# Reordered weight splits, statistics and value tiles at the start of an attention stage

**Trace summary.** How to read it: one execution, slowest core, us unless ns; L and a number is a source line. 1 busy time by engine, 2 the same in 40 slices (tenths; PEclk the granted TensorE clock), 3 DMA queues, 4 the chain that set the end, 5 groups by cost and what they waited for, 6 DMA issues and landing times.

```text
span 1092.8 us, 15358 instructions
## 1 busy us (share of the span) xinstructions
PE 1016.9 (93%) x5573; PEld 754.4 (69%) x5573; DVE 634.2 (58%) x1058; ACT 456.0 (42%) x1058; POOL 305.8 (28%) x421
## 2 busy tenths in 40 slices
PE   4889999999999877996799999999999999999997
PEld 2655666666666435763488888888888888888886
DVE  5677976887676673556344444444443444444588
ACT  3378898888888864655211111111111111111100
POOL 1447756767665741553400000000000000000000
PEclk9899999999999967998799999999999999999999
DMA  8101121120130104531410010100101001000042
GB/s 319 62 1 49 49 94 54 50 87 11 60 114 23 49 10 165 203 134 40 136 57 20 1 39 20 39 20 1 39 20 39 20 0 40 20 1 0 12 160 79
DMA packets 29779, 63.83 MB, mean 58 GB/s; under 512 B 1852, under 2 KB 6272, under 8 KB 28168
## 3 DMA queue, kind: packets, MB, share of 16 engines
q1 hardware_dynamic: 26888, 56.53, 14.6%
q10 hardware_dynamic: 2688, 6.29, 1.5%
q0 software_dynamic: 128, 0.03, 0.0%
HBM read 46.06 MB, written 16.79 MB: 58 GB/s over the span
## 4 chain that ended last, share of the span: by engine, by line
PE 49%; DVE 1%; issue 0%; DVEq 0%
PE bank L1486 32%; PE bank L1504 15%; PE bank L959 1%; PE bank L967 1%; PE bank L964 1%; DVE last_y L1603 1%; DVE acc L1607 0%; DVE acc L1589 0%; DVE act_f L1559 0%; DVE acc L1592 0%; DVE pair_x_hi L1565 0%; DVEq L1606 0%; DVE pair_x_lo L1567 0%; DVEq L1547 0%; DVEq L1557 0%
## 5 line engine op out<-in xcount | busy, mean ns | idle before, releaser
L806 DVE TENSOR_REDUCE neg_max<-bank 128x1 f32<-128x512 f32 x256 | 158.7, 681 | 71.7 <-PE bank L430 71.7
L608 ACT ACTIVATE probs<-bank,neg_max 128x512 f32<-128x512 f32 x256 | 174.2, 694 | 20.5 <-DVE neg_max L806 19.7
L1559 DVE SCALAR_TENSOR_TENSOR act_f<-bank,ffn_scale,act_f 128x512 f32<-128x512 f32 x64 | 48.0, 750 | 227.9 <-PE bank L1486 227.9
L1537 ACT ACTIVATE act_f<-bank,ffn_scale 128x512 f32<-128x512 f32 x64 | 44.1, 689 | 324.3 <-PE bank L1486 324.3
L454 PEld LDWEIGHTS bank<-ident,probs 128*128 128x128 f32 x640 | 79.4, 148 | 82.5 <-issue 56.9
L588 ACT ACTIVATE probs_t<-bank 128x128 f32<-128x128 f32 (+3 forms) x256 | 106.2, 443 | 53.1 <-PE bank L454 52.0
L454 PE MATMUL bank<-ident,probs 128*128 128x128 f32 x640 | 113.6, 294 | 11.6 <-ACT probs_t L588 8.9
L905 POOL TENSOR_SCALAR_AFFINE_SELECT probs_t<-probs_t 128x128 f32<-128x128 f32 x256 | 82.8, 328 | 122.4 <-ACT probs_t L588 120.8
L1578 DVE TENSOR_TENSOR acc<-bank,acc 128x512 f32<-128x512 f32 x112 | 77.2, 689 | 53.6 <-PE bank L1504 53.5
L1504 PE MATMUL bank<-wdn_hi,pair_x_hi 128*128 128x512 f32 x256 | 102.8, 401 | 2.2 <-DVE last_y L1603 2.2
L1486 PE MATMUL bank<-h_hi,wug_hi 128*128 128x512 f32 x256 | 101.1, 395 | 1.8 <-DVEq L1547 1.8
(11 more groups left out here) (201 smaller groups left out, 1790.1 us busy)
## 6 DMA issues: line engine op xcount, KB each, us to landing
wdn<-in_L_ffn_W_down SPq DMA_DIRECT2D x4, 1024.0 KB, 4.8
tile_b<-in_L_wmod SPq DMA_DIRECT2D x4, 1024.0 KB, 5.4
attn_d<-attn_out SPq DMA_DIRECT2D x16, 256.0 KB, 2.0
wd_d<-wdn SPq DMA_DIRECT2D x4, 1024.0 KB, 4.0
xs<-in_L_attn_x SPq DMA_DIRECT2D x4, 1024.0 KB, 6.7
x_d<-xs SPq DMA_DIRECT2D x16, 256.0 KB, 3.2
raw_dn<-wd_d SPq DMA_DIRECT2D x8, 512.0 KB, 3.2
raw_ug<-in_L_ffn_W_up SPq DMA_DIRECT2D x8, 512.0 KB, 3.5
```

The source lines that it names most:

```text
L608: nc.scalar.activation(probs[:, u % HG, :], s_bank[u % HG][:], ACT.Exp, bias=neg_max[:, m % 2, u:u + 1], accum_out=row_sum[:, m % 2, u:u + ...
L806: nc.vector.tensor_reduce(neg_max[:, m % 2, u:u + 1], s_bank[h][:], AX.X, ALU.max, negate=True).then_inc(s["neg_max_done"], 1)
L1537: nc.scalar.activation(act_f[:, ib % 2, :], g_bank[ib % 2][:], ACT.Silu, scale=fs[:, 1, e * EB + ib:e * EB + ib + 1]).then_inc(s["silu_don ...
L1559: nc.vector.scalar_tensor_tensor(out=f, in0=u_bank[ib % 2][:], scalar=fs[:, 0, e * EB + ib:e * EB + ib + 1], in1=f, op0=ALU.mult, op1=ALU. ...
```

**Starting point.**

| what | value |
|---|---|
| median of 3 runs | 1094.01 us (1093.73 to 1094.31) |
| profiled execution | 1094.55 us, its span 1092.8 us |
| TensorE busy (matmul) | 1016.9 us, 93% of the span |
| VectorE, ScalarE, GpSimd busy | 634.2, 456.0, 305.8 us |
| TensorE busy from 40 to 50, 50 to 60, 60 to 70, 70 to 80, 80 to 90 us | 10.00, 8.58, 8.59, 9.35, 8.76 us |
| granted TensorE clock in the same five | 0.81, 1.00, 1.00, 0.83, 1.00 |
| TensorE busy from 130 to 260 us | 125.55 of 130 us |

**Task.**

```python
h = _layernorm(x, axis=-1) * (1 + ca) + sa
# _L0_attn_ref(h, ...)
q = (x @ Wq + bq).reshape(Bsz, Tl, NH, HS).transpose(0, 2, 1, 3)
k = (x @ Wk + bk).reshape(Bsz, Tl, NH, HS).transpose(0, 2, 1, 3)
v = (x @ Wv + bv).reshape(Bsz, Tl, NH, HS).transpose(0, 2, 1, 3)
q = apply_rope(q)
k = apply_rope(k)
attn = jnp.einsum('bhqd,bhkd->bhqk', q, k) * scale
attn = jax.nn.softmax(attn, axis=-1)
attn = attn * tril[None, None, :, :]
out = jnp.einsum('bhqk,bhkd->bhqd', attn, v)
...
x = x + ga * _L0_attn_ref(h, ...)
h = _layernorm(x, axis=-1) * (1 + cb) + sb
x = x + gb * _L0_ffn_ref(h, ...)
```

**Patch.** Ahead of the first group, the split of the value weights is moved forward: on ScalarE its high part comes before the evacuation of q and k of group 0, on VectorE its low part before the rotary work of k. The rotary addition of k of group 0 goes from GpSimd to VectorE. In group 0, the projection of k of group 1 changes places with value tile 1, its evacuation on ScalarE moves from round 2 to round 1, and VectorE adds the value bias of tile 0 after, no longer before, the rotary work and the statistics of batch 1, and that of tile 1 in round 1. The preparation of constants for later stages moves from group 0 to group 5. In round 0 of each group but the first, the transposition of the last head's probabilities of the round before is issued ahead of the first three passes of the projection and no longer after them.

```diff
@@ projections(m, q)
             if m == 0:
-                return ((("v", 0, 0, 12), ("v", 1, 0, 12)), (("k", 1, 0, 12), ("v", 2, 0, 12)),
+                return ((("v", 0, 0, 12), ("k", 1, 0, 12)), (("v", 1, 0, 12), ("v", 2, 0, 12)),
                         (("v", 3, 0, 12),), (("q", 2, 0, 12),))[q]
@@ project(kind, m, lo, hi), TensorE
-                    elif (kind, m) == ("k", 1):
-                        pe.wait_ge(s["v_free"], 2)
                     elif kind == "k" and m:
                         pe.wait_ge(s["qk_free"], qk_freed("q", m))
                     elif (kind, m) == ("v", 1):
-                        pe.wait_ge(s["qk_free"], qk_freed("q", 1))
+                        pe.wait_ge(s["qk_free"], qk_freed("k", 1))
+                    elif (kind, m) == ("v", 3):
+                        pe.wait_ge(s["v_free"], 2)
                     elif (kind, m) == ("v", 2):
                         pe.wait_ge(s["v_free"], 1)
@@ rounds, TensorE
                     work = projections(m, q)
+                    if u0 and q == 0:
+                        probs_transposes(u0 - 1)
                     if work:
                         kind, i, lo, hi = work[0]
                         begun = min(hi, lo + 3)
                         project(kind, i, lo, begun)
-                    if u0:
+                    if q:
                         probs_transposes(u0 - 1)
                     if work and begun < hi:
                         project(kind, i, begun, hi)
@@ ScalarE
             evac_norm(0, 3)
+            split_hi(2)
             act.wait_ge(s["bias_scaled"], 1)
             evac_qk(0, 0)
             evac_qk(0, 1)
-            split_hi(2)
...
-                    if q == 2 and m < M - 1:
+                    if q == (2 if m else 1) and m < M - 1:
                         evac_qk(m + 1, 1)
@@ VectorE
             rope_swap(0, 0)
             rope_sin(0, 0)
+            split_lo(2)
             rope_swap(0, 1)
             rope_sin(0, 1)
-            split_lo(2)
+            dve.wait_ge(s["sin_done"], 2)
+            dve.wait_ge(s["cos_done"], 2)
+            dve.wait_ge(s["rotated"], 1)
+            nc.vector.tensor_tensor(qk_rot[:, 0, 1, :], qk_rot[:, 0, 1, :], qk_swap[:, 1, :], ALU.add).then_inc(s["rotated"], 1)
...
                     if q == 0:
                         if m:
                             inverse(m - 1)
-                        else:
-                            add_v_bias(0)
                         if m < M - 1:
                             rope_swap(m + 1, 0)
                             rope_sin(m + 1, 0)
                         if m == 0:
-                            add_v_bias(1)
                             for tt in range(NT):
                                 norm_stats(1, tt)
                             norm_aggregate(1)
+                            add_v_bias(0)
                     if q == 1:
                         if m == 0:
+                            add_v_bias(1)
                             normalize(1)
                             add_v_bias(2)
...
+                        if m == G + 1:
+                            constants()
...
                         if m == 0:
                             split_norm(1, 0)
-                            constants()
@@ GpSimd
             for which in range(2):
                 rope_cos(0, which)
-                rope_add(0, which)
+                if which == 0:
+                    rope_add(0, which)
```

**Predicted.** TensorE was taken as the limit in attention (125.6 of 130 us busy) and in the feed-forward stage after it. Gains of 1.6 + 0.9 + 1.3 = 3.8 us gave 1090.2 us, range 1086.8 to 1093.4 us.

**Outcome.** Run time went down by 0.92%.

The changed kernel takes 1083.96 us (median of 4 runs, 1082.37 to 1084.60) against 1093.87 us: ratio 0.9908, 95% interval 0.9891 to 0.9925, so 8 to 12 us faster. The forecast was 1090.2 us with a range down to 1086.8; the direction was right and the size too small by more than half.

A forecast was written before the change was run, and what follows sets the result against it.

The forecast's parts named there:

- The transposition, taken as neutral: Transposition moved in 15 groups: counted as neutral, since TensorE's waits around it sum to 18.3 us over all rounds.
- The way to slower that the forecast feared: Moved transposition finds its bank not yet evacuated: 15 groups times 0.69 us, less 3.8 us, gives 1100.6 us; slower 0.08.
- The start, 1.6 us forecast: Ahead of the first scores: with the split moved ahead, VectorE's rotary addition ends near 36.2 instead of 37.82, 1.6 us gained.
- The clock after the first wait, 1.3 us forecast: After the 3.3 us gap: reduced clock costs about 2.8 us; half the gap may spare it, half counted, 1.3 us.
- The second round, 0.9 us forecast: Second round: value tile 1 later and statistics in the gap, normalization ends about 1 us sooner, 0.9 us gained.

**Why the prediction was wrong.**

The kernel went from 1093.9 to 1084.0 us where 1090.2 was forecast. The attention runs through 16 groups of heads, each in four rounds, and a round is read here from its scores to the next. The main cause of the gain is two parts of the change for which the forecast counted nothing: the transposition moved up (3.6 us) and the constants moved out of the first group (1.7 us), together 5.3 of the 11.6 us gained between the first and the last scores. With these two put back, the changed kernel took 0.9968 of the time before; with them, 0.9908. The rest is the new order of the first rounds (1.7 us), a round that follows it in which TensorE's clock no longer falls (1.6 us), a round that the new start shortens (1.0 us), and the last groups, where one more fall of the clock stayed away (2.4 us); the first round is 0.2 us longer. Behind the last scores 1.55 us are lost again.

**The transposition, taken as neutral.** This step failed, and it weighs most. The forecast argued that TensorE's waits on ScalarE around this place are short (18.3 us over all rounds), and gave the part no term. That looked at the wrong engine. In the first round of a group ScalarE's chain of evacuations and exponentials ends last: it could begin the evacuation of the last head 0.30 us sooner than TensorE had transposed it (3.88 against 3.58 us into the round), because three projection passes stood ahead, and every later exponential of the round was late by as much; TensorE then waited 0.41 us at the next scores. With the transposition ahead, ScalarE does not wait, TensorE's wait is 0.16 us, and the round takes 5.58 instead of 5.87 us. Moved alone, this gave 3.7 us in 14 groups by the trace (ratio 0.9978, 0.9962 to 0.9993). With TensorE's order left alone and only ScalarE's evacuation put after one more exponential, the round took 5.57 us: the cause is ScalarE's wait, not the sequence on TensorE. The gain is small in each round and comes 14 times. The way to slower that the forecast feared, the moved transposition finding its bank not yet evacuated, did not come: in those 14 rounds TensorE does not wait ahead of a transposition.

**The constants, not priced at all.** Three operations on VectorE, 1.7 us together, stood in its queue ahead of the row maxima of the first group's last round, where the maxima were the next thing on the way to the scores. With them moved alone, that round took 6.42 instead of 8.09 us, and the next one 6.31 instead of 7.87 us, since TensorE's clock no longer fell: 3.2 us (ratio 0.9949, 0.9925 to 0.9974). In the changed kernel only the first 1.7 us are theirs: with the constants back in their old place and the rest of the change kept but for the transposition, the next round took 6.31 us all the same. In their new place they take as long and the round's 4.94 us do not change.

**The start, 1.6 us forecast.** The long GpSimd addition did move to the first place, as forecast; the size was off. The forecast priced VectorE's new addition at 0.69 us, but it met GpSimd's cosine product for the next group and took 1.67 us, and the cosine product ahead of it met VectorE's sine product and took 1.71 us where 1.31 was counted. From the first cosine product to the first scores the path became 0.3 us shorter (8.99 to 8.69 us); with the old start that path took 8.98 to 9.03 us in three profiles and 8.41 and 8.42 us in two others, so not even the 0.3 us are sure. With the new start alone the time did not change (ratio 0.9993, 0.9976 to 1.0011). The Trainium skill, in "SBUF — State Buffer", section "SBUF: two separate sides", says that a VectorE instruction with two inputs in SBUF and a GpSimd instruction that reads SBUF need the same pair of ports, which goes for a whole instruction to the one that starts first, while the other is blocked. The trace agrees: VectorE's addition takes 0.69 us alone and 1.67 us begun behind a GpSimd product, and GpSimd's addition 1.29 us alone and 3.27 us begun behind the weight split of 2.28 us.

**The clock after the first wait, 1.3 us forecast.** Not gained, and here the mechanism failed and not only the size. The forecast let the fall of the clock depend on the length of the wait and hoped that half the wait might spare it. The wait was 2.94 us instead of 3.33, the granted clock from 40 to 50 us was 0.82 (0.81 before), and the first round took 10.00 instead of 9.78 us. Over the eight profiles the first scores took 2.09 us after waits of 2.94 to 3.45 us, and 1.14 us after the three longest, 3.46, 3.64 and 3.88 us, where the first round took 8.56 to 8.60 us. A shorter wait did not spare the fall; what decides it stays open.

**The second round, 0.9 us forecast.** Right in mechanism, and larger: the row maxima start sooner (ScalarE's wait 2.73 to 0.22 us) and the wait for the normalized rows is gone (1.42 us). With the new order alone, the second and third rounds gave 1.72 us.

**What else moved.** The third round of the second group became 0.95 us shorter wherever the new start was in the kernel. A cast on VectorE that took 1.49 us while a GpSimd operation on the feed-forward weights ran beside it took 0.51 us, where that operation began later than the cast; that this is the whole of it was read from the rows and not tried apart. In the changed kernel's profile one fall of the clock late in the attention is missing (7.76 to 6.27 us in the last round of the group before the last two), which no single part of the change removed; it stands in this one profile only and is not credited to the change. Against it, the last passes of the program ran 0.43 us apart instead of 0.23, and took back 1.4 us; that is so in four of the eight profiles, each with the new start or the new order of rounds, and was not tried apart.

**What to carry to other kernels.**

When a change reorders a queue, give every moved instruction a term, and read it on the engine whose chain ends last in that round, not on the busiest one: here 93% of the span was TensorE, and about half of the gain came from an evacuation that ScalarE began 0.30 us late, 14 times, and from 1.7 us of housekeeping on VectorE ahead of a reduction. Housekeeping belongs in a round whose interval it does not change. Where several parts act in different rounds, the intervals between like instructions separate them far better than the total time.

**What the runs showed of the hardware.**

The granted clock did not follow the wait ahead of it alone. The first scores ran slow (2.09 us) in five profiles after waits of 2.94 to 3.45 us and at full speed (1.14 us) in three after 3.46 to 3.88 us. After the same two waits of TensorE at the end of the first group (1.36 to 1.38 and 0.61 to 0.62 us) the clock fell in the four profiles that have these waits and the old order of the first rounds (the next round took 7.65 to 7.94 us) and stayed at 2.4 GHz in the two with the new one (6.30 and 6.31 us); what decides between them was not isolated. Identical code at the start, in the kernel before and in the one with only ScalarE's order changed in later groups, took 9.78 and 8.60 us in the first round. The falls compared here cost 1.2 to 1.6 us each (9.78 against 8.60, 7.76 against 6.27, 7.87 against 6.31 us), and their places differ from profile to profile, so of a change of this size a part is the clock's.

The same small operations changed length with what GpSimd did beside them: the scaling of a 128x32 tile took 1.30 us in the first group, beside a GpSimd addition of 1.29 us, and 0.30 in the sixth; the product of a 128x16 tile took 0.20 us in the first and 1.20 in the sixth, beside a GpSimd operation of 1.27 us.
